# A four-layer graph network on one core: the last stage regrouped around its recurrence

### What does this kernel compute?

```python
# local branch: attention over edges
h_local = elu((agg + x.reshape(n, NH, FOUT)).reshape(n, NH * FOUT) + gat_b)
h_local = layer_norm(h_local, ln_local_g, ln_local_b)
# global branch: a recurrence over the nodes in sorted order
def step(h, t):
    dA_t, dBx_t, C_t = t
    h = dA_t * h + dBx_t            # 256 channels x 16 states
    return (h, h @ C_t)
_, y = lax.scan(step, zeros, (dA, dBx, Cm))
y = (y + xc * D_param) * silu(z)
y = y @ out_proj_w.T
h_attn = layer_norm(x + y[inv], ln_global_g, ln_global_b)
gate = sigmoid(h_local @ wl.T + h_attn @ wg.T)
h = gate * h_local + (1.0 - gate) * h_attn
ff = relu(h @ ff1_w.T + ff1_b) @ ff2_w.T + ff2_b
out = layer_norm(h + ff, ln2_g, ln2_b)
x = x + out
```

### Which lines change?

In the last stage:

- TensorE spreads the first B row before the transposes of the attention result. The products of states with C are added to y one state later than they are made, where it was two. The last product is made by VectorE.
- xc times D is made by ScalarE during the recurrence and added to y in PSUM by TensorE; VectorE then multiplies PSUM by silu(z) directly.
- The sum of the local branch, its bias, its ELU (with relu and exp instead of min and max) go to GpSimd and ScalarE during the recurrence. Its statistics stand on VectorE right after the last scan.
- The norms' weights are applied by ScalarE when it copies the transposed tiles out of PSUM; the copies that are not transposed get them from GpSimd (local) and VectorE (global) apart.
- The last third of the back product goes by output tile, with a signal for each bank.
- The feed-forward's float32 matmuls become three float16 ones each (high by high, low by high, high by low). The weights are split by ScalarE and GpSimd in the recurrence, the activations by ScalarE and VectorE.
- The output goes out in two stores, three tiles and two tiles.

```diff
+            for k, (a, b) in enumerate(OUT_PARTS):
+                sp.wait_ge(S("out_ready"), k + 1)
+                for lo, hi in SPLIT:
+                    sp.dma_start(x_rows(out)[lo:hi, a:b], x[lo:hi, a:b]).then_inc(S("out_done"), 16)
...
+            def low_ff(j):
+                pool.wait_ge(S("ff_high"), 2 * j + 2)
+                pool.tensor_tensor(ff16[j][:, 1], W(f"ff{j + 1}", 1024), ff16[j][:, 0], ALU.subtract
+                                   ).then_inc(S("ff_low"), 1)
+
             for n in range(NS):
+                if n == 3:
+                    pool.wait_ge(S("att_used"), 1)
+                    pool.tensor_tensor(sa, sa, hn[:, :, :], ALU.add).then_inc(S("sa_sum"), 1)
+                if n == 5:
...
+                    pool.tensor_tensor(sa, sa, row("gat_b"), ALU.add).then_inc(S("sa_sum"), 1)
+                if n in (8, 10):
+                    low_ff((n - 8) // 2)
+                if n == 13:
+                    pool.wait_ge(S("elu_in"), 4)
+                    pool.tensor_tensor(sa, sa, el, ALU.add).then_inc(S("sa_sum"), 1)
                 for c in range(C):
                     k = C * n + c
+                    if k == C * NS - 1:
+                        break
...
+            pool.wait_ge(S("hl_ready"), 1)
+            pool.tensor_tensor(el, hl, row("lnl_g"), ALU.mult).then_inc(S("el_ready"), 1)
+            pool.wait_ge(S("el_ready"), 1)
+            pool.tensor_tensor(el, el, row("lnl_b"), ALU.add).then_inc(S("el_ready"), 1)
...
+            def beside(n):
+
+                if n in (1, 2):
+                    act.wait_ge(S("sp_ln"), 1)
+                    act.activation(xcD[:, n - 1], xc[:, n - 1], ACT.Copy, scale=pc("D", n - 1)).then_inc(S("xcD_ready"), 1)
+                if n in (3, 5):
+                    name = f"ff{(n - 1) // 2}"
+                    act.activation(W(name, 1024), W(name, 1024), ACT.Copy, scale=FSCALE).then_inc(S("ff_high"), 1)
+                if n in (4, 6):
+                    act.wait_ge(S("ff_high"), n - 3)
+                    act.activation(ff16[n // 2 - 2][:, 0], W(f"ff{n // 2 - 1}", 1024), ACT.Copy).then_inc(S("ff_high"), 1)
+                if n == 8:
+                    act.wait_ge(S("sa_sum"), 2)
+                    act.activation(el, sa, ACT.Relu, scale=-1.0).then_inc(S("elu_in"), 1)
+                if n == 9:
...
+                    act.activation(el, el, ACT.Exp, scale=-1.0).then_inc(S("elu_in"), 1)
+                if n == 10:
...
+                    act.activation(el, el, ACT.Copy, bias=-1.0).then_inc(S("elu_in"), 1)
+                if n == 11:
+                    act.activation(sa, sa, ACT.Relu).then_inc(S("elu_in"), 1)
...
+                beside(n)
+            norm_sqrt(5)
...
+            act.wait_ge(S("shift5_ready"), 1)
+            for s in range(NT):
+                last = act.activation(hl[:, s], sa[:, s], ACT.Identity, bias=shift5[:, s:s + 1], scale=rstd5[:, s:s + 1])
+            last.then_inc(S("hl_ready"), 1)
+
+            def scaled_transposed(k, dst, name):
                 act.wait_ge(S("tr_done"), k)
                 for c in range(C):
                     act.activation(dst[:, c], PS[:, 2 * c * BANK:2 * c * BANK + 640]
-                                   .rearrange("p (s n) -> p s n", s=NT)[:, :, 0:T], ACT.Copy
-                                   ).then_inc(S("hT_ready"), 1)
+                                   .rearrange("p (s n) -> p s n", s=NT)[:, :, 0:T], ACT.Identity,
+                                   bias=pc(name + "_b", c), scale=pc(name + "_g", c)).then_inc(S("hT_ready"), 1)
...
+            pe.wait_ge(S("parts_ready"), 1)
+            row_of(0, 0)
             for d in range(NT):
                 for h in range(NH):
...
             for n in range(NS):
-                if n:
-                    pe.wait_ge(S("C_ready"), n)
-                row_of(0, n)
-                if n >= 2:
-                    add_states(n - 2, 0)
                 pe.wait_ge(S("B_used"), C * (n + 1))
                 row_of(1, n)
-                if n >= 2:
-                    add_states(n - 2, 1)
...
+                if n == 1:
+                    pe.wait_ge(S("att_used"), 1)
+                    pe.wait_ge(S("xcD_ready"), 1)
+                    add_to_y(0, xcD[:, 0], True)
+                elif n == 4:
+                    pe.wait_ge(S("xcD_ready"), 2)
+                    add_to_y(1, xcD[:, 1], False)
+                elif n:
+                    add_states(n - 1, 0)
+                if n + 1 < NS:
+                    pe.wait_ge(S("C_ready"), n + 1)
+                    row_of(0, n + 1)
+                if n in (1, 4):
+                    add_states(n - 1, 0)
+                if n:
+                    add_states(n - 1, 1)
+            for c in range(C):
+                add_states(NS - 1, c)
...
+            def hidden(m, a):
+                at_ = 2 * (m % 2) * BANK
+                for lo, hi in pieces(at_, at_ + N):
+                    for c in range(C):
+                        for b in range(2 - a):
+                            last = mm(PS[:, lo:hi], w1[:, b, c, 128 * m:128 * m + 128], hfT[:, a, c, lo - at_:hi - at_],
+                                      start=a + b + c == 0, stop=False, skip_group_check=True)
+                return last
+
+            pe.wait_ge(S("ff_low"), 2)
             for m in range(2 * C + 1):
                 if m < 2 * C:
                     if m >= 2:
                         pe.wait_ge(S("f1_ready"), m - 1)
-                    wide(2 * (m % 2) * BANK, 128, [(w1[:, c, 128 * m:128 * m + 128], hfT[:, c]) for c in range(C)]
-                         ).then_inc(S("ff1_mm"), 1)
+                        pe.wait_ge(S("f1_low"), m - 1)
+                    hidden(m, 0)
+                    pe.wait_ge(S("hlow_ready"), 5 * C)
+                    hidden(m, 1).then_inc(S("ff1_mm"), 1)
                 if m:
                     pe.wait_ge(S("f1_ready"), m)
-                    rows_product(4, f1T[:, m - 1], w2_[:, m - 1], m == 1, "ff2_mm" if m == 2 * C else None)
+                    for b in range(2):
+                        rows_product(4, f1T[:, 0, m - 1], w2_[:, b, m - 1], m == 1 and b == 0)
+                    pe.wait_ge(S("f1_low"), m)
+                    rows_product(4, f1T[:, 1, m - 1], w2_[:, 0, m - 1], False, "ff2_mm" if m == 2 * C else None)
...
             dve.wait_ge(S("scanned"), C * NS)
+            dve.wait_ge(S("C_ready"), NS)
+            dve.tensor_tensor(hc_end, hss[(NS - 1) % 2][:, C - 1], Cs[:, (NS - 1) % 2], ALU.mult).then_inc(S("hc_last"), 1)
+            dve.wait_ge(S("sa_sum"), 3)
+            for s in range(NT):
+                last = dve.bn_stats(st[:, s], sa[:, s])
+            link(last)
             dve.wait_ge(S("y_added"), C * NS)
             for c in range(C):
-                link(dve.scalar_tensor_tensor(xc[:, c], xc[:, c], pc("D", c), PS[:, Y_AT[c]:Y_AT[c] + N],
-                                               ALU.mult, ALU.add))
-                dve.tensor_tensor(xc[:, c], xc[:, c], zT[:, c], ALU.mult).then_inc(S("yT_ready"), 1)
-
-            dve.wait_ge(S("sa_sum"), 2)
-            dve.tensor_scalar(sb_, sa, 0.0, None, ALU.min).then_inc(S("elu_in"), 1)
-            link(dve.tensor_scalar(sa, sa, 0.0, None, ALU.max))
+                dve.tensor_tensor(xc[:, c], zT[:, c], PS[:, Y_AT[c]:Y_AT[c] + N], ALU.mult).then_inc(S("yT_ready"), 1)
...
+            for m in range(2 * C):
+                dve.wait_ge(S("f1_ready"), m + 1)
+                link(dve.tensor_scalar(f1_sum[:, m % 2], tr(0, m % 2), 1 / FSCALE, pc("ff1_b", m), ALU.mult, ALU.add))
+                dve.scalar_tensor_tensor(f1T[:, 1, m], f1_sum[:, m % 2], 0.0, f1T[:, 0, m], ALU.max, ALU.subtract
+                                         ).then_inc(S("f1_low"), 1)
```

More of the change, by code:

```diff
@@ L247, in gnn_kernel @@
         sa = cut(a1(5938, NT * D, T), NT)
-        sb_ = hl
+        el = cut(a1(2048, NT * D, T), NT)
+        xcD = cut(a0(8200, 1250), C)
+        hc_end = a0(21875, N)
+        ff16 = [A0[:, 10700 + 1024 * j:11724 + 1024 * j].bitcast(F16).rearrange("p (k n) -> p k n", k=2)
+                for j in range(2)]
         ha = cut(a1(8498, NT * D, T), NT)
@@ L407, in _ @@
             sp.dma_start(xw, xw_in).then_inc(S("xw_in"), 16)
[L408 to L411, removed]
+            for k, (a, b) in enumerate(OUT_PARTS):
+                sp.wait_ge(S("out_ready"), k + 1)
+                for lo, hi in SPLIT:
+                    sp.dma_start(x_rows(out)[lo:hi, a:b], x[lo:hi, a:b]).then_inc(S("out_done"), 16)
+            sp.wait_ge(S("out_done"), 32 * len(OUT_PARTS))
         @block.gpsimd
@@ L1069, in _ @@
             last.then_inc(S("l3_mm"), 1)
-            pe.wait_ge(S("dt_ready"), 1)
-            pe.wait_ge(S("parts_ready"), 1)
-            def add_states(n, c):
[L1075 to L1081, removed]
@@ L1083, in row_of, with add_to_y @@
-            def row_of(k, n):
-                wide(3 * BANK, 128, [(pick[:, k * NS + n:k * NS + n + 1].to_broadcast([128, 128]), parts)]
```

(107 more changed lines are left out.)

53 lines of the change are left out of this document (31 added, 22 removed).

### Where does the old version spend its time?

The page is one execution under the profiler, slowest core; times in us unless marked ns, Lnnn a source line. Parts: engine busy times, 40 slices in busy tenths (PEclk is TensorE's granted clock), DMA queues, the critical chain, the costliest instruction groups (busy, mean ns, idle before and its releaser), DMA issues.

```text
span 641.3 us, 10896 instructions
## 1 busy us (share of the span) xinstructions
PE 475.1 (74%) x3735; PEld 373.9 (58%) x3736; DVE 431.6 (67%) x871; ACT 224.9 (35%) x344; POOL 159.8 (25%) x124
## 2 busy tenths in 40 slices
PE   1688788994899867777565678498894777785791
PEld 1488765674899767777554645265342444474561
DVE  6665785324654476777197369779897999879505
ACT  5435552201334200000197223159843444330320
POOL 0000000200000078787848600000001466630000
PEclk9978999997799988999659869789695799986986
DMA  5000001004288613333424760000000000000001
GB/s 180 2 2 0 1 1 66 1 1 163 61 280 273 217 36 82 87 82 83 97 60 113 146 253 1 1 1 0 2 0 1 1 0 0 1 1 1 0 1 40
DMA packets 18406, 37.47 MB, mean 58 GB/s; under 512 B 8856, under 2 KB 10900, under 8 KB 17604
## 3 DMA queue, kind: packets, MB, share of 16 engines
q1 hardware_dynamic: 8126, 26.58, 13.0%
q0 software_dynamic: 10240, 10.33, 6.7%
HBM read 24.37 MB, written 12.44 MB: 57 GB/s over the span
## 4 chain that ended last, share of the span: by engine, by line
PE 43%; DVE 18%; POOL 12%; issue 12%; ACT 9%; DMA 4%; ACTq 0%; SPq 0%; DVEq 0%; POOLq 0%
POOL A L438 12%; PE PS L915 8%; PE PS L818 7%; PE PS L748 7%; PE PS L859 5%; PE PS L758 5%; PE PS L1059 4%; DVE A L1580 3%; DMA A<-table,idx 3%; PE PS L956 2%; ACT A L622 2%; DVE st L1171 2%; ACT A L581 2%; PE PS L739 1%; PE PS L1079 1%
## 5 line engine op out<-in xcount | busy, mean ns | idle before, releaser
L438 POOL DMA_INDIRECT A<-table,idx x80 | 107.8, 1348 | 139.7 <-issue 128.8
L818 PE MATMUL PS<-A 125*125 (+1 forms) x1520 | 115.1, 241 | 33.2 <-issue 20.3
L818 PEld LDWEIGHTS PS<-A 125*125 125x125 f16 x1520 | 111.0, 154 | 37.1 <-issue 37.1
L449 POOL TENSOR_TENSOR A<-A 128x625 f32<-128x625 f32 x32 | 41.2, 1291 | 155.2 <-ACT A L700 127.7
L1409 DVE TENSOR_SCALAR A<-iota,edgef,A 125x626 f16<-125x626 f16 x160 | 62.9, 467 | 20.2 <-PE PS L805 19.5
L748 PE MATMUL PS<-A 128*125 128x256 f16 (+1 forms) x330 | 55.1, 325 | 11.3 <-ACT A L714 4.6
L748 PEld LDWEIGHTS PS<-A 128*125 128x125 f16 (+1 forms) x330 | 46.8, 162 | 17.5 <-ACT A L714 5.3
L915 PE MATMUL PS<-A 128*125 128x256 f16 x480 | 54.4, 277 | 2.1 <-DVE A L1364 2.1
L915 PEld LDWEIGHTS PS<-A 128*125 128x125 f16 x480 | 54.2, 138 | 2.2 <-issue 2.2
L956 PE MATMUL PS<-A 125*125 125x256 f16 x200 | 33.7, 335 | 19.2 <-ACT A L581 11.6
L1423 DVE SCALAR_TENSOR_TENSOR A<-A,edgew 125x256 f16<-125x256 f32 (+1 forms) x80 | 32.9, 480 | 18.9 <-ACT A L581 18.8
(11 more groups left out here) (254 smaller groups left out, 741.4 us busy)
## 6 DMA issues: line engine op xcount, KB each, us to landing
table<-A SPq DMA_DIRECT2D x16, 560.0 KB
A<-in_w SPq DMA_DIRECT2D x16, 256.0 KB, 3.8
A<-in_w SPq DMA_DIRECT2D x1, 2560.0 KB, 9.1
A<-in_w SPq DMA_DIRECT2D x1, 1536.0 KB, 8.5
counts<-A SPq DMA_DIRECT2D x1, 1367.2 KB
A<-counts SPq DMA_DIRECT2D x1, 1367.2 KB
A<-table,idx POOLq DMA_INDIRECT x80, 4.0
A<-in_rows SPq DMA_DIRECT2D x1, 1280.0 KB, 12.0
```

The costliest lines, as they stand in the source:

```text
L438: pool.indirect_dma_start(gath_of(t // GR, t % GR), None, table.rearrange("r n f -> (r n) f"), bass.IndirectOffsetOnAxis(idx[:, t:t + 1], ...
L449: pool.tensor_tensor(hc[:, c], hss[n % 2][:, c], Cs[:, n % 2], ALU.mult).then_inc(S("hc_ready"), 1)
L818: mm(PS[0:T, at_:at_ + T], src_[:, s * T:s * T + T], onehot, start=False, stop=False, skip_group_check=True)
```

### How long did it take before?

| what | value |
|---|---|
| median of three runs | 642.74 us (639.56 to 644.42) |
| the profiled execution: its own time, its span | 643.1 us, 641.3 us |
| mean granted TensorE clock | 0.872 of full speed |
| TensorE matmul busy | 475.1 us (74%) |
| VectorE busy | 431.6 us (67%) |
| ScalarE busy | 224.9 us (35%) |
| GpSimd busy | 159.8 us (25%) |
| last stretch of 152.3 us, from 489.00 to the end | recurrence to about 559, the rest behind it |
| VectorE in the 67 us from 489.00 to 556.00 | 65.39 us busy |

### What was predicted before the run?

One path sets the time: VectorE through sixteen scan steps, then two norms while TensorE waits, then TensorE through gate and feed-forward. Savings 2 + 9.3 + 5 + 0.5 = 16.8 us give 626 us, range 618 to 634.

### What happened to the run time?

New time over old: 0.9721, so faster.

The changed kernel takes 624.53 us (median of four runs, 621.60 to 626.72) against 641.30 us for the kernel before (the three runs told above and a fourth, 639.56 to 644.42). The ratio is 0.9721, with a 95% interval of 0.9687 to 0.9755, so 16.8 us less by the medians and 16 to 20 by the interval.

A forecast was written before the change was run, and what follows sets the result against it.

The forecast's parts named there:

- Start of the recurrence: VectorE idles 3.71 us for the first B row behind attention transposes; row put ahead: 3.7 us less, 1.7 charged, net 2.
- the charge for adding xc times D in TensorE: In step 1 the next B row stands behind ScalarE's late copy of xc times D and its PSUM addition: 1.7 us.
- y about 2 us sooner: End of the recurrence: the last state product on VectorE and the smaller lag of additions bring y about 2 us sooner.
- From y to the wl product: Middle, 26.3 us before: without the ELU, statistics and affine maps TensorE sets it at 19 us, so 7.3 less.
- the output product at 6.1 us: Between y and the wl product: one term of the 19 us that TensorE needs, about 6.1 us.
- the transposes and copy at 3.7 us: Between y and the wl product: one term of the 19 us that TensorE needs, an estimated 3.7 us.
- Both affine maps gone from the path: Between y and the wl product: both affine maps leave with the ELU and its statistics, so TensorE sets that stretch.
- Feed-forward: VectorE waits 19.46 us for it; three 16-bit matmuls replace one float32: 5 us less if the low halves keep pace.
- About three quarters: Feed-forward: float32 matmul 0.45 us, 16-bit 0.11, three replacing one; about three quarters of the wait is left, 14.5 us.
- Two stores: End of the kernel: the earlier first store gives 0.5 us.
- The sum: Whole change: 2 + 9.3 + 5 + 0.5 = 16.8 us less.
- The feared case: Inserted ScalarE and GpSimd passes push each recurrence step out 1 to 2 us, feed-forward waits for low halves: 645 us.

### Why was the prediction right?

The forecast was 626 us with a range of 618 to 634 and a chance of 0.92 for a gain of over 1%; measured were 624.53 us against 641.30, a ratio of 0.9721 (0.9687 to 0.9755). The main cause is in the stretch after the scans, between y (the recurrence's finished output) and the wl product (the gate's product with the local rows): TensorE no longer waits for VectorE's local branch, nor ScalarE for the global variances with finished local transposes in front of it. From y to the start of the feed-forward it was 44.28 us before and is 33.38 us now, 10.9 of the 18.9 us that the stage lost in the traces. With the local chain on VectorE, the square root ahead of the copies, and the D product (xc times D) on VectorE again, it was 44.32 us. That this meets 44.28 so closely is partly luck: the output product stayed 1.7 us faster than before, and the wl product was 1.4 us slower.

- **Start of the recurrence: forecast 3.7 us less, 1.7 us charged, net 2. Measured net 0.6.** The first B row ahead of the attention transposes gave 3.8 us by the two traces (no run put it back): the first multiply starts 2.54 us after the attention copy instead of 6.32. The step that was mis-sized is the charge for adding xc times D in TensorE. VectorE waited 2.65 us in state 2, and state 7 started 0.66 us late, where I had put nothing. With the D product on VectorE again, the first wait was 0.81 us, the second was gone, and the scans ended 2.6 us sooner. The mechanism of the charge was right: the next B row stands in TensorE's queue behind the wait for ScalarE's copy (1.58 us) and behind the addition (2.45 us). Only its size was off. Later in the recurrence, at the full clock, such an addition takes 1.29 us, so an estimated 1.2 us of the first wait are the low clock's, about what the charge lacked there; the second wait was not foreseen.
- **y about 2 us sooner: measured 1.74 us.** It rests on the two traces alone; no run isolated it.
- **From y to the wl product: forecast 7.3 us less, since TensorE would set the pace. Measured 9.8 us.** The mechanism was right: with the local chain alone on VectorE again the stretch was 21.7 us instead of 16.5. Two terms were mis-sized. I took the output product at 6.1 us, close to the 6.24 us that it took before at a mean granted clock of 0.73; it took 4.6 us at the full clock (1.00 in this stretch, 0.80 before). It took 4.58 us in every experiment as well, so this gain comes from a part that none of them undid; before, TensorE had waited 1.97 us just ahead of it, 0.97 us with the change. And I took the transposes and copy at 3.7 us; they took 2.95 us. The order on ScalarE was not named at all: before, the square root of the global norm stood ahead of the copies of the local transposes, which had been done for 2 us. Swapped back alone, it cost 3.2 us up to the wl product, but 1.4 us of these came from a GpSimd pass that the change itself had put beside the variances.
- **Both affine maps gone from the path: right for the local norm, not shown for the global one.** I counted the weights of both norms among what leaves the path. With the local chain on VectorE again TensorE waits until the end of its second affine pass, so the local ones had been on the path. For the global ones this was not so in the form tested: with the local chain already on VectorE, moving the global weights there as well changed the stage by 0.2 us (146.07 and 146.24 us), since they lie beside the wl product. In the changed kernel, where that product ends sooner, no run tried them.
- **From the wl product to the feed-forward: nothing forecast, 1.1 us measured.** The wl product took 4.58 us instead of 6.13, for TensorE came to it at full clock. It is a consequence of the stretch ahead: with the square root put back, the same product took 7.08 us.
- **Feed-forward: forecast 5 us less, measured 4.5.** Back in float32 alone it took 18.6 us instead of 14.6. The low float16 halves of the activations, two VectorE passes per block, keep pace: VectorE waits 0.5 us for TensorE ahead of the last sum, and TensorE has no gap in front of its products. "About three quarters" was near: thirty float16 products take 3.54 us where ten float32 ones take 4.49.
- **Two stores: forecast 0.5 us, measured 1.2 for the last norm and the stores together.** By the traces 0.4 us lie ahead of the end of the norm's last pass, where the first affine pass now runs while ScalarE takes the square root, and 0.8 us behind it. No run undid the two stores alone.
- **The sum.** 16.8 us was forecast and 18.9 us found in the stage. The terms were between 1.4 us too much and 2.5 us too little, so part of the errors cancelled. That the medians differ by just 16.8 us too is partly luck: the first 480 us, the same in both kernels, varied by some 4 us between executions.

The feared case, a recurrence pushed out state by state by the inserted passes, did not come: apart from the two waits, VectorE goes on at 4.12 to 4.27 us per state, before at 4.12 to 4.15 from state 3 on. ScalarE and GpSimd had 2.0 and 1.4 us idle per state, and the passes put into it (1.05 to 1.26 us on ScalarE, 2.1 to 2.5 us on GpSimd) moved no scan except perhaps those from state 7 on, where TensorE waited for a GpSimd product behind an inserted sum; without the additions of xc times D, and with the sums still there, no state came late. That the products with C are needed only one state later is my reason for it; no run tested it.

### What carries over to other kernels?

Before a pass is made faster, look at which engines idle beside a loop that another engine bounds: thirteen inserted passes fitted beside these scans nearly free, while the two products with D that TensorE had to add, the first in front of the next B row, cost 2.6 us. In an engine that works in program order, an instruction that waits for a late value belongs behind those whose inputs are ready; here that swap alone was worth 3.2 us (an estimated 1.8 without the GpSimd pass that held the late value up), and 5.8 with the clock. When TensorE's waits go, count its products behind them at the full clock.

### What did the runs show of the hardware?

- The clock turns a wait into a longer one. The same wl product of ten float32 matmuls took 4.58 us with no long wait ahead, 6.05 us after a stretch with a wait of 4.32 us, and 7.08 us after one of 4.93 us. In the first case the granted clock was 1.00, TensorE's upper level of 2.4 GHz. The window of the last product, in the kernel with the square root put back ahead of the copies, shows a mean of 0.65, part of it at the lower level of 1.2 GHz. The last wait alone does not settle the price: the product took 6.13 us in the kernel before and 7.55 us with three parts undone, both times after waits of about 4.3 and 3.28 us with the transposes between them.

```profile
582.80:590.00 7.20, 7.20 (x23) 5.88 (x24) 7.06 (x8) 0.00 (x0) 0.00 (x0) 0.65 0.00 0
```

- A GpSimd pass can hold up a VectorE instruction of five elements. In the changed kernel the addition of epsilon to the variances took 1.59 us, from 575.01 to 576.60, while GpSimd's add ran until 576.57; in the kernel with the local chain on VectorE, where GpSimd has nothing there, it took 0.17 us. With the square root put back ahead of the copies, where the add ran until 580.96 and the addition ended at 580.98, these 1.4 us lay on the path to the wl product. In the kernel before, the second multiply with silu(z) took 2.17 us instead of 0.81 beside such an add that ended at 567.65:

```profile
564.53 0.81 DVE L1589 TENSOR_TENSOR A<-A 128x625 f32<-128x625 f32 x1
564.69 2.96 POOL L455 TENSOR_TENSOR A<-A 125x1280 f32<-125x1280 f32 x1
...
566.15 2.17 DVE L1589 TENSOR_TENSOR A<-A 128x625 f32<-128x625 f32 x1
```

  The Trainium skill, "SBUF — State Buffer", section "Who interferes with whom", says that VectorE and GpSimd share a pair of ports under an exclusive lock, which a VectorE instruction takes if it has two SBUF inputs or runs in a two-port mode. The trace agrees: the multiplies and sums that read PSUM, and the statistics, kept their times beside the same GpSimd passes. The addition of epsilon has a single SBUF input, so it falls under the rule only if it ran in a two-port mode, which no row shows. What it cost the end of the changed kernel is little, because the global rows' transposes wait for the wl product almost as long.
